# A graph network's edge stream: counting one-hots 13 blocks ahead of the message sums

## The edit

Thirteen even blocks of the opening (8 to 32) count two blocks each. From there on counts run 13 blocks ahead of the sums, and the last 13 blocks count nothing. In phase 18 the gates stand in blocks 0 to 2 of the tail (3 to 5 before), on three banks instead of two; what follows from them moves up two to three blocks. 18 strips are done in the tail (13 before), 12 early strips after it (11 before), on four banks. The late ring has 21 pieces (7 before), loaded in the tail. The last nodes' transposes, the first part of their gates and phase 18's root product move from behind the stream into it.

```diff
-LAST_UNITS = {8: 5, 9: 5, 10: 5, 11: 5, 12: 6}
+LAST_UNITS = {5: 4, 6: 4, 7: 6, 8: 6, 9: 4, 10: 3, 11: 3, 12: 6}
 STREAMED = sum(LAST_UNITS.values()) // 2
-EARLY = STREAMED + 11
+EARLY = STREAMED + 12
+LATE_FROM, LATE_EACH = 6, 3
+LATE_RING = LATE_EACH * (TAIL - LATE_FROM)
+TWICE = range(8, 8 + 2 * TAIL, 2)
+
+def counted(c):
+    first = c + sum(x < c for x in TWICE)
+    return range(min(first, BLOCKS), min(first + 1 + (c in TWICE), BLOCKS))
...
 def gates_at(k, ph):
     if ph.p == ITER:
-        return {3: [0, 1], 4: [2, 3], 5: [4]}.get(k, [])
+        return {0: [0, 1], 1: [2, 3], 2: [4]}.get(k, [])
...
+        early_bank = [pse[0], pse[1], psw[1], ramp_bank]
...
         def gate_bank(ph, t):
-            return (psa[2], psw[1], ramp_bank)[t] if ph.col else psw[t % 2]
+            return psa[t % 3] if ph.p >= ITER else psw[t % 2]
...
 # sync
+                    if k >= LATE_FROM:
+                        for c in range(LATE_EACH * (k - LATE_FROM), LATE_EACH * (k - LATE_FROM + 1)):
+                            load_late(c)
...
 # scalar: body
-                for j in range(PAIRS):
-                    act.wait_ge(a_done, s.times(PAIRS, j + 1))
-                    nc.scalar.copy(a_sb[s.c % AR][0:RW, j, :], psa[BANK[j]][0:RW, :], saturate=False).then_inc(a_out, 1)
+                for n in counted(s.c):
+                    a = Step(0, n)
+                    if n >= AR:
+                        act.wait_ge(a_stored[n % AR], a.turn(AR, 16, 1))
+                    for j in range(PAIRS):
+                        act.wait_ge(a_done, a.times(PAIRS, j + 1))
+                        nc.scalar.copy(a_sb[n % AR][0:RW, j, :], psa[BANK[j]][0:RW, :], saturate=False).then_inc(a_out, 1)
...
+                        if j == 3 and n == counted(s.c)[0]:
+                            relu(s)
...
 # vector: body
+                ahead = [Step(0, n) for n in counted(s.c + 1)] if s.c < BLOCKS - 1 else []
+                twice = s.c in TWICE
+
+                def second_sums():
+                    add_gathered(s, 1)
+                    if s.c >= 1:
+                        add_segment(s.back(1), seg_at[x])
+
                 add_gathered(s, 0)
...
-                if more:
-                    twins(nxt)
+                if ahead and not twice:
+                    twins(ahead[0])
                 segment_hot(s)
                 add_at(0)
-                if more:
-                    rows(nxt)
+                if twice:
+                    second_sums()
+                    twins(ahead[0])
+                if ahead:
+                    rows(ahead[0])
                 add_at(1)
-                if more:
-                    cols(nxt, 0)
-                add_gathered(s, 1)
-                if s.c >= 1:
-                    add_segment(s.back(1), seg_at[x])
+                if ahead:
+                    cols(ahead[0], 0)
+                if not twice:
+                    second_sums()
...
                 add_at(2)
-                if more:
-                    cols(nxt, 1)
+                if ahead:
+                    cols(ahead[0], 1)
                 add_at(3, 4, 5)
+                for nxt in ahead[1:]:
+                    twins(nxt)
+                    rows(nxt)
+                    cols(nxt, 0)
+                    cols(nxt, 1)
...
 # tensor
             def gate_work(k, ph):
...
-                if k == 7 and ph.p == ITER:
+                if k == 5 and ph.p == ITER:
                     turn_x(ph)
+                if k == 6 and ph.p == ITER:
+                    root_product(ph)
+                if k == 8 and ph.p == ITER:
+                    turn_nodes(LAST[1])
+                if 9 <= k < 9 + LAST[1].tiles and ph.p == ITER:
+                    node_part(k - 9)
...
+                if len(order) > 1:
+                    for j in range(PAIRS):
+                        counts(order[1], j)
                 if k is not None:
                     gate_work(k, ph)
...
             block_loop(pe, body)
-            gate_work(2, LAST[1])
...
-            for t in (0, 1):
-                node_part(t)
-            root_product(LAST[0])
-            pe.wait_ge(seg1_ready, BLOCKS)
-            node_part(2)
             segment(Step(0, BLOCKS - 1)).then_inc(e_done, 1)
             pe.wait_ge(agg_done, BLOCKS)
```

More of the change, by code:

```diff
@@ L666 @@
 assert sum(UNITS.values()) == TS
-LAST_UNITS = {8: 5, 9: 5, 10: 5, 11: 5, 12: 6}
+LAST_UNITS = {5: 4, 6: 4, 7: 6, 8: 6, 9: 4, 10: 3, 11: 3, 12: 6}
 STREAMED = sum(LAST_UNITS.values()) // 2
-EARLY = STREAMED + 11
+EARLY = STREAMED + 12
+LATE_FROM, LATE_EACH = 6, 3
+LATE_RING = LATE_EACH * (TAIL - LATE_FROM)
+TWICE = range(8, 8 + 2 * TAIL, 2)
+assert STREAMED * 2 == sum(LAST_UNITS.values()) and (EARLY - STREAMED) % 4 == 0 and TWICE[-1] < OPEN - 1
+def counted(c):
+    first = c + sum(x < c for x in TWICE)
+    return range(min(first, BLOCKS), min(first + 1 + (c in TWICE), BLOCKS))
+assert counted(BLOCKS - TAIL - 1)[-1] == BLOCKS - 1 and not counted(BLOCKS - TAIL)
 def units_of(k, p):
@@ L730, in stream @@
         strip = [m.sb(f"strip{k}", [P, PT, LOS], fp8) for k in range(RING)]
-        late = [m.sb(f"late{k}", [P, 3, LOS], fp8) for k in range(RING)]
+        late = [m.sb(f"late{k}", [P, 3, LOS], fp8) for k in range(LATE_RING)]
         degs, degsum = m.sb("degs", [P, TS]), m.sb("degsum", [P, 1])
@@ L747, in stream @@
         last_bank = [pse[0], pse[1], psw[1], psw[0]]
+        early_bank = [pse[0], pse[1], psw[1], ramp_bank]
+        last_xq = psa[2]
         made = psa4[:].rearrange("p (c x) -> p c x", x=512)
@@ L778, in stream, with late_in_of @@
         QP = (C + 1) // 2
+        def late_in_of(c):
+            return late_in[c // LATE_EACH % (LATE_RING // LATE_EACH)]
         def strips_in(q):
@@ L814, in body @@
             def body(s, k=None, ph=None):
-                if k == 0:
+                if k == 0 and ph.p < ITER:
                     load_phase(ph)
+                if k == PH - 2 and ph.p == ITER - 1:
+                    load_phase(LAST[0])
                 if s.c % (PH // 2) == 8 and s.c > PH // 2:
@@ L821, in body @@
                     sp.dma_start(ea[s.c % 2][0:DE], h.ea_blocks[bass.ds(s.times(1), 1)]).then_inc(ea_in[s.c % 2], 16)
-                if k == (9 if ph and ph.p < ITER else 6):
+                if k == (9 if ph and ph.p < ITER else 3):
                     for x in range(AR):
                         sp.wait_ge(a_stored[x], 16 * uses(x, PH * (ph.p + 1)))
-                if k == 8 and ph.p == ITER:
+                if k == 4 and ph.p == ITER:
                     load_phase(LAST[1])
@@ L833, in body, with load_late @@
                         load_strip(ph, c, strip[c % RING], strip_in[c % RING])
-                if k == 3 and ph.p:
+                if k is not None and ph.p and k == (3 if ph.p < ITER else 5):
                     store_r(Phase(0, ph.p - 1))
+                if k is not None and ph.p == ITER:
+                    if k == LATE_FROM:
+                        for x in range(AR):
+                            sp.wait_ge(a_stored[x], 16 * uses(x, BLOCKS))
+                    if k >= LATE_FROM:
+                        for c in range(LATE_EACH * (k - LATE_FROM), LATE_EACH * (k - LATE_FROM + 1)):
+                            load_late(c)
+                    if k == 9:
+                        store_r(ph)
+            def load_late(c):
+                if c >= LATE_RING:
+                    sp.wait_ge(strip_done, ITER * C + EARLY + c - LATE_RING + 1)
+                load_strip(LAST[1], c, late[c % LATE_RING], late_in_of(c))
             sp.sem_inc(r_stored, 1)
@@ L840, in _ @@
             block_loop(sp, body)
[L842 to L845, removed]
             def load_last(c):
@@ L850, in load_last @@
                 load_strip(LAST[0], c, strip[c % RING], strip_in[c % RING])
-            for c in range(STREAMED, STREAMED + RING):
+            for c in range(STREAMED, EARLY + RING):
                 load_last(c)
-            for x in range(AR):
-                sp.wait_ge(a_stored[x], 16 * uses(x, BLOCKS))
-            for c in range(RING):
+            for c in range(LATE_RING, C):
                 load_late(c)
-            store_r(LAST[0])
-            for c in range(STREAMED + RING, EARLY + RING):
+                if c == LATE_RING + 3:
+                    store_r(LAST[1])
+            for c in range(EARLY + RING, C):
                 load_last(c)
[L861 to L865, removed]
         @block.gpsimd
@@ L907, in relu, with keep_nodes, sigmoid @@
                 nc.scalar.activation(hid[s.c % 2][:], yg[s.c % YR][:], ACT.Relu).then_inc(relu_done, 1)
-            def gate_work(k, ph):
[L910 to L916, removed]
-                for t in gates_at(k, ph):
[L918 to L921, removed]
-                if k == 7 and ph.p == ITER:
+            def keep_nodes(ph):
+                T = ph.tiles
+                act.wait_ge(xq_turned, ph.n(1, 1))
+                for lo in range(0, T, 4):
+                    hi = min(lo + 4, T)
```

(161 more changed lines are left out.)

25 lines of the change are left out of this document (10 added, 15 removed).

## The program it belongs to

```python
# layer 0
h = relu(concat([x[src], edge_attr]) @ W1.T + b1)
agg = segment_sum(h @ W2.T + b2, dst, n)
r, z, n_ = gates(agg @ Wih.T + bih, x @ Whh.T + bhh)   # sigmoid, sigmoid, tanh
x = layernorm(x + (1 - z) * n_ + z * x)
# layer 1
agg = segment_sum(x[dst], src, n)
mean = agg / max(segment_sum(1, src, n), 1)
x = layernorm(x + mean @ weight + x @ root_weight + bias)
```

## Baseline

| | |
|---|---|
| median of three runs | 4230.5 us (4230.45 to 4239.15) |
| the profiled execution | 4222.47 us, span 4220.4 us |
| busy: PE, DVE, ACT, POOL | 91%, 67%, 56%, 72% |
| granted PE clock, mean | 0.931 |
| chain that ended last | POOL 33%, PE 32%, issue 14%, DVE 9%, DMA 7% |
| gathers (POOL, L877, both buffers) | 2495 + 625, about 950 ns each |
| one-hots of a block on DVE | twins 229 ns, rows 662 ns, cols 2 x 815 ns |
| casts of a block on ACT (L964) | 5 x 585 ns |

### One profiled run, no edit

The page is one execution under the profiler, slowest core; times in us unless marked ns, Lnnn a source line. Parts: engine busy times, 40 slices in busy tenths (PEclk is TensorE's granted clock), DMA queues, the critical chain, the costliest instruction groups (busy, mean ns, idle before and its releaser), DMA issues.

```text
span 4220.4 us, 87203 instructions
## 1 busy us (share of the span) xinstructions
PE 3841.1 (91%) x30236; PEld 3431.2 (81%) x30236; DVE 2816.6 (67%) x7205; ACT 2350.3 (56%) x4230; POOL 3039.9 (72%) x3223
## 2 busy tenths in 40 slices
PE   5688999998999899999999999999899999899987
PEld 4677878797979788978888888879797978797876
DVE  4655767666666666666666676767666666666666
ACT  2355555555555555555555555555655565555544
POOL 2777777777777777777777777777777777777741
PEclk8778999999989998999999999999998999999999
DMA  7744657575757565656666575657575756565656
GB/s 207 144 123 124 178 148 179 147 185 144 184 143 183 145 177 152 173 155 171 162 160 169 152 177 149 182 146 184 141 189 140 185 148 177 149 173 156 169 144 170
DMA packets 1016894, 683.89 MB, mean 162 GB/s; under 512 B 818072, under 2 KB 857317, under 8 KB 1016074
## 3 DMA queue, kind: packets, MB, share of 16 engines
q1 hardware_dynamic: 828003, 292.94, 29.7%
q0 software_dynamic: 104320, 217.85, 19.5%
q10 hardware_dynamic: 84134, 167.43, 12.5%
HBM read 497.94 MB, written 179.87 MB: 161 GB/s over the span
## 4 chain that ended last, share of the span: by engine, by line
POOL 33%; PE 32%; issue 14%; DVE 9%; DMA 7%; ACT 2%; DVEq 1%; POOLq 0%; SPq 0%; ACTq 0%
POOL ring L877 26%; PE stream_psw L1341 9%; PE stream_pse L1326 7%; POOL stream_yg L877 6%; PE stream_psa L1335 6%; PE stream_pse L1318 6%; DMA ring<-y,ring 5%; DVE stream_col L1067 2%; DMA stream_yg<-y,ring 1%; DVE stream_row L1062 1%; ACT stream_a_sb L964 1%; ACT stream_hid L907 1%; DVE ring L1045 1%; PE stream_pse L1341 1%; PE stream_psw L1398 1%
## 5 line engine op out<-in xcount | busy, mean ns | idle before, releaser
L877 POOL DMA_INDIRECT ring<-y,ring x2495 | 2370.4, 950 | 765.5 <-issue 715.6
L964 ACT CAST stream_a_sb<-stream_psa 98x512 fp8e3<-98x512 f32 x3125 | 1758.8, 585 | 1153.0 <-PE stream_psa L1335 1091.2
L1335 PE MATMUL stream_psa<-stream_col,stream_row 128*98 128x256 f16 x6250 | 1180.2, 289 | 201.0 <-ACT stream_a_sb L964 149.0
L1341 PE MATMUL stream_psw<-stream_strip,stream_z 128*128 128x256 fp8e3 x9070 | 1290.0, 273 | 26.1 <-DVE stream_sums L1077 20.5
L1045 DVE TENSOR_TENSOR ring<-stream_pse,ring 128x384 f32<-128x384 f32 x1000 | 486.0, 486 | 966.0 <-DMA ring<-y,ring 798.3
L1326 PE MATMUL stream_pse<-w1b,ring 128*128 128x128 f32 x6250 | 1031.7, 299 | 49.4 <-DVE ring L1045 34.6
L1067 DVE TENSOR_TENSOR stream_col<-stream_psa,stream_twin 128x1536 f16<-128x1536 f16 x1250 | 1019.0, 815 | 0.0
L1335 PEld LDWEIGHTS stream_psa<-stream_col,stream_row 128*98 128x98 f16 x6250 | 739.8, 131 | 321.5 <-ACT stream_a_sb L964 226.4
L1341 PEld LDWEIGHTS stream_psw<-stream_strip,stream_z 128*128 128x128 f16 x9070 | 885.6, 98 | 124.7 <-issue 35.9
L1326 PEld LDWEIGHTS stream_pse<-w1b,ring 128*128 128x128 f32 x6250 | 874.1, 206 | 96.8 <-issue 57.9
L1318 PEld LDWEIGHTS stream_pse<-stream_seg,stream_hid 128*128 128x128 f32 x6250 | 802.0, 204 | 0.7
(11 more groups left out here) (195 smaller groups left out, 1524.4 us busy)
## 6 DMA issues: line engine op xcount, KB each, us to landing
A<-stream_a_sb ACTq DMA_DIRECT2D x625, 245.0 KB
stream_strip<-A SPq DMA_DIRECT2D x1862, 80.0 KB
ring<-in_ea_blocks_dram SPq DMA_DIRECT2D x625, 160.0 KB
ring<-y,ring POOLq DMA_INDIRECT x2500
stream_yg<-y,ring POOLq DMA_INDIRECT x625
prologue_xt<-in_xT_dram SPq DMA_DIRECT2D x14, 448.0 KB, 5.6
y<-prologue_ysb SPq DMA_DIRECT2D x14, 448.0 KB, 4.6
out_dram<-stream_hid ACTq DMA_DIRECT2D x24, 256.0 KB, 3.6
```

What stands on the lines that cost most here:

```text
L877: nc.gpsimd.indirect_dma_start(out=yg[s.c % YR][:, t, :], out_offset=None, in_=h.y, in_offset=bass.IndirectOffsetOnAxis(ap=idx[s.c // (PH ...
L964: nc.scalar.copy(a_sb[s.c % AR][0:RW, j, :], psa[BANK[j]][0:RW, :], saturate=False).then_inc(a_out, 1)
L1335: last = nc.tensor.matmul(psa[BANK[j]][0:RW, e * LOS:(e + 1) * LOS], row1[s.c % 2][:, 2 * j + e, :], col1[s.c % 2][:, 2 * j + e, :], start ...
L1341: last = nc.tensor.matmul(bank[:, 0:LOS], zz[:, n // 2, n % 2, :], tiles[:, n // 2, :], start=(first and n == 0), stop=(final and n == hi ...
```

## Forecast, written ahead of the run

GpSimd's gathers, one each 1.25 us, pace the 625-block stream; PE lags at its end, and PE and DVE bound stretches behind it. 13 - 1 - 1 + 2.7 + 1.5, about 15 us gained: 4215 us, range 4206 to 4230.

## Measured

Run time stayed within half a per cent, down by 0.18%.

The changed kernel takes 4222.0 us (median of 20 runs, 4217.0 to 4234.9), the kernel before 4230.5 us (20 runs, 4226.8 to 4239.2): ratio 0.9982, with 95% of 0.9976 to 0.9989. It is 8 us faster.

The account below looks back on a forecast made before the run.

Parts of the forecast that it names:

- The stream hides the doubled counts: In 13 blocks of the opening, GpSimd's gathers should hide the counts moved there with their comparisons and casts: 0 to 2 us.
- The last gate product 13 us earlier: At the stream's end, if PE kept up fully, the last gate product would end near 4070, 16 us earlier; 13 taken.
- node parts out of the way: Behind the last relu: node parts and one root product go into the stream; part of the 16 us, not sized separately.
- the last relu about 8 us earlier: At the stream's end, PE relieved of the counts keeps up with the gathers, so relu would end near 4064.5.
- PE's room: In the last 13 blocks, ten more half strips fit into what the counts leave, though PE's work still fills most time.
- The clock may dip: At the stream's end, PE's clock may dip; with PE's remaining work, the reason to take 13 us of 16.
- One early strip more, 1.1 us: Behind the last gate product, one more early strip costs 1.1 us.
- Six strips and the late pieces, 2.7 and 1.5 us: After the stream, six strips move from the PE-bound to the DVE-bound stretch, 2.7 gained; 21 pieces loaded ahead relieve transfers, 1 to 2.
- The way to slower: In the opening, each doubled block holds a gather back by 2.5 us; 13 cost 32 us, time 4247; slower given 0.09.

## Review

### Why the prediction was right in direction and its gain nearly twice too large

Forecast were 4215 us, 15 us faster; measured 4222.0, 8 us faster (ratio 0.9982). The main cause of the gain is that the last nodes' transposes and node parts (the first part of their gates), and the root product, no longer stand on PE between the last relu and the last gate product: that stretch fell from 14.4 to 5.3 us (some 1.6 us of it because the clock there was at half for 3.4 us in the profile of before). With the transposes and node parts alone put back behind the stream the kernel took 1.0008 times the time of before (0.9997 to 1.0019): the gain was gone. The main cause of the shortfall is that SP, which issues the late pieces, became the pace of the last blocks.

- **The stream hides the doubled counts (0 to 2 us forecast): borne out in the opening.** In a window of the opening GpSimd issued 17 gathers in 20 us as before while DVE's and ACT's busy time rose by 3 and 6 us; from block 9 to block 35 no gather was held back.
- **The last gate product 13 us earlier: the step that failed; half of it came.** The forecast had two halves, 16 us together, of which 13 were taken: node parts out of the way, and the last relu about 8 us earlier (its end near 4064.5 for 4072.2) as PE keeps up with the gathers. The first came (9.1 us). The second did not: counted from block 612's first gather (the first of the last 13 blocks) the last relu started at 96.2 us in a second profile of the changed kernel, the first being of an execution 12 us above the median; before it was 92.6, so it came 3.6 us later. The gate product came 5.5 us earlier in place of 13.
- **Why the relu came late.** The forecast looked at PE, DVE and ACT and not at SP's program. The 21 late pieces add six issues of 0.65 us to each of the last seven blocks, ahead of the load of the next block's edge features; the last four steps from relu to relu took 31.2 us, and PE waited 4.9 us for these loads. With the late pieces issued by ACT, same bytes, the four steps took 23.7 us, and the kernel 0.9968 of before (0.9954 to 0.9983) where the changed kernel beside it had 0.9986. These 7.5 us are the size of the shortfall. That the gate product would then come 13 us earlier is an estimate from this difference; no run shows it: in that trace it came 8.4 us earlier than before, with 10.2 us of the gates at half clock, and 10.0 us in another at full clock, in which PE did added work in the gates' blocks.
- **PE's room was smaller than it looked.** With the late pieces issued by ACT PE was busy for 30.00 of 30 us: the half strips and node parts that went into the stream fill what the counts left, and a block takes 5.9 us against the gathers' 6.25. What the gates' blocks lose (8 us for a block with two of them) and the block after the blend (9 us) is made up by only 0.3 us a block; with SP out of the way PE was still 11 to 12 us behind the last gather. No run put the counts back into the last blocks, so what the lead of the counts is worth by itself was not measured.
- **"The clock may dip": it did, in some executions.** In the first profile 24 us of the gates ran at half clock and cost about 11 us; in the second none. It is not what the shortfall rests on: the second profile, with none, is of an execution of 4219.4 us, and of the 20 executions only the three slowest, the first profile's among them, have a mean granted clock under 0.931; without them the median is 4221.9 us. Adding matmuls where the counts had been did not change the time (4220.8 us against 4220.3). What sets the clock is not settled.
- **One early strip more, 1.1 us: outweighed by a term left out.** From the gate product to the first late piece it took 13.0 us, 14.4 before; with four banks PE no longer waits between early strips (a wait of 2 us before). That is 2.5 us better than forecast and by luck hides a part of the miss above.
- **Six strips and the late pieces, 2.7 and 1.5 us: the sum came out.** From the first late piece to the end 120.2 us became 115.5, 4.7 less for 4.2 forecast (6.4 less against the second profile of before). The two terms were not measured apart.
- **The way to slower (a gather held back in each doubled block) did not occur.**

From block 612 on the second profile of the changed kernel is 11.6 and 14.0 us shorter than the two of before, and the medians differ by 8. Up to block 612 the stream took 5 us more on average in six profiles with the counts ahead than in the two of before; that would be the rest, but the ranges overlap, and whether the change made the stream slower there was not shown.

### What to carry over

When work is moved into a stretch, the issuing queue is part of that stretch's budget: count its issues a block, times their duration in the queue's timeline, and look at which load stands behind them in program order. An engine that a change relieves is not ahead by the time relieved when the same change gives it other work; add up what the stretch must do after the change and compare it with the pace that it is to reach. Take a second profile when the profiled run lies far from the median.

### What was not expected of the hardware

The issue of half a late piece (48 KB) held SP for 0.65 us, against 2.3 us from issue to landing by the median. The Trainium skill, "DMA: Bandwidth & Descriptors", section "Issuing engines are not separate DMA queues", says that starting DMAs on several engines only saves the issuing sequencer's time, "which is usually small relative to the DMA itself". The traces agree that this time is what is saved, and differ in its weight: with 9 to 13 issues a block it set the pace of the last blocks, and moving six of them to ACT took 7.5 us off four blocks.

In the first profile PE ran the gates at a granted clock of 0.52 for 20 us with its busy time at 20.00 of 20 us. Ahead of the fall PE had waited 2.5 us for DVE; in the second profile it waited 1.9 us at the same place and kept its clock, and in two other kernels with the counts ahead it waited 1.9 and 1.8 us and lost it for 10 and 27 us. In all eight profiles the clock is 1.0 or 0.5 at any moment, and the same stretch had 0, 0, 7, 10, 24 and 27 us at half in the six with the counts ahead. The Trainium skill, "TensorE: Matmul & The Clock Gate", section "Part 1: The HAM clock gate", gives 1.2 and 2.4 GHz as the clock's two states; these traces agree.
